# Grouped-query attention: values as the stationary operand, probability sums on GpSimd

### What does this kernel compute?

```python
kv_in = jnp.concatenate([context_hidden, draft_hidden], axis=1)   # 1601 + 64 rows
k = (kv_in @ Wk.T)...   # 4 heads of 128; RMS norm, rotary positions
v = (kv_in @ Wv.T)...   # 4 heads of 128
k = jnp.repeat(k, N_REP, axis=1)   # N_REP = 4
v = jnp.repeat(v, N_REP, axis=1)
scores = jnp.einsum('bhqd,bhkd->bhqk', q, k) * SCALE
probs = jax.nn.softmax(scores, axis=-1)
attn = jnp.einsum('bhqk,bhkd->bhqd', probs, v)
attn = attn.transpose(0, 2, 1, 3).reshape(bsz, draft_len, H * HD)
return attn @ Wo.T
```

### What was edited?

The weighing has the values as the stationary operand and the probabilities of one key head's four query heads (256 columns) as the moving one, so that its result comes out with the head dimension on the partitions, as the output projection needs it. The ones column is gone. GpSimd adds up the probability blocks in `weight_sum`. After the last block two matmuls with a matrix of ones (one for each half of the heads) sum that over the keys and spread the sums over all partitions. VectorE takes reciprocals of the full 128x512 halves and multiplies. The turns by TensorE and the copies by ScalarE are gone.

```diff
             def _(g):
+                    for j, (lo, n) in enumerate(KEYS):
+                        if j == 0:
+                            continue
+                        g.wait_ge(prob_done.sem, prob_done.at(b, j + 1))
+                        if j >= 2:
+                            g.wait_ge(added.sem, added.at(b, j - 1))
+                        total = weight_sum[0:n, :, :].rearrange("p h k -> p (h k)")
+                        so_far = total if j >= 2 else prob[0:n, 0, :, :].rearrange("p i k -> p (i k)")
+                        now = prob[0:n, j % SLOTS, :, :].rearrange("p i k -> p (i k)")
+                        g.tensor_tensor(total, so_far, now, ALU.add).then_inc(added.sem, 1)
...
-                    for m in range(2):
-                        a.wait_ge(attn_turned.sem, attn_turned.at(b, m + 1))
-                        a.copy(attnT[:, 4 * m:4 * m + 4, :],
-                                             turned_ps[m].rearrange("p (i k) -> p i k", i=4)).then_inc(attnT_done.sem, 1)
...
-                        for i in range(PAIRS):
-                            mm = pe.matmul(pv_ps[:, i // 3, i % 3 * 129:i % 3 * 129 + 129], prob[0:n, j % SLOTS, i, :],
-                                           v_sb[0:n, j, i // 2, :], start=(j == 0 and i % 3 == 0),
+                        for g in range(KV):
+                            mm = pe.matmul(pv_ps[:, g // 2, g % 2 * 256:g % 2 * 256 + 256], v_sb[0:n, j, g, :],
+                                           prob[0:n, j % SLOTS, 2 * g:2 * g + 2, :], start=(j == 0 and g % 2 == 0),
                                            stop=(j == len(KEYS) - 1), skip_group_check=True)
                         mm.then_inc(pv_done.sem, 1)
...
+                    pe.wait_ge(added.sem, added.at(b, len(KEYS) - 1))
+                    for half in range(2):
+                        pe.matmul(total_ps[half], K.ones[:, :], weight_sum[:, half, :], start=True,
+                                  stop=True).then_inc(total_done.sem, 1)
                     pe.wait_ge(ctx_loaded.sem, ctx_loaded.at(b + 1))
                     unit(b + 1, 0)
-                    pe.wait_ge(attn_done.sem, attn_done.at(b))
-                    for m in range(2):
-                        for i in range(4):
-                            turn = pe.transpose(turned_ps[m][:, i * P:(i + 1) * P], attn[:, 4 * m + i, :], K.ident[:, :])
-                        turn.then_inc(attn_turned.sem, 1)
                     unit(b + 1, 1)
...
                         if j >= SLOTS:
                             v.wait_ge(pv_done.sem, pv_done.at(b, j - SLOTS + 1))
+                            v.wait_ge(added.sem, added.at(b, max(1, j - SLOTS)))
...
                     v.wait_ge(pv_done.sem, pv_done.at(b, len(KEYS)))
-                    for m in range(3):
-                        heads = min(3, PAIRS - 3 * m)
-                        last = v.reciprocal(inv[:, 3 * m:3 * m + heads],
-                                            pv_ps[:, m, 0:heads * 129].rearrange("p (i d) -> p i d", d=129)[:, :, 128])
-                    last.then_inc(inv_done.sem, 1)
-                    v.wait_ge(inv_done.sem, inv_done.at(b))
-                    for i in range(PAIRS):
-                        last = v.tensor_scalar(attn[:, i, :], pv_ps[:, i // 3, i % 3 * 129:i % 3 * 129 + 128],
-                                               inv[:, i:i + 1], None, ALU.mult)
-                    last.then_inc(attn_done.sem, 1)
+                    for half in range(2):
+                        v.wait_ge(total_done.sem, total_done.at(b, half + 1))
+                        v.reciprocal(inv[:, half, :], total_ps[half]).then_inc(inv_done.sem, 1)
+                    for half in range(2):
+                        v.wait_ge(inv_done.sem, inv_done.at(b, half + 1))
+                        v.tensor_tensor(attnT[:, 4 * half:4 * half + 4, :].rearrange("p i k -> p (i k)"), pv_ps[:, half, :],
+                                        inv[:, half, :], ALU.mult).then_inc(attnT_done.sem, 1)
```

More of the change, by code:

```diff
@@ L1018, in context_gqa @@
         q_low = S.sb("q_low", [P, H, SEQ], BF16)
-        v_sb = S.sb("v", [P, len(KEYS), KV, D + 1])
+        v_sb = S.sb("v", [P, len(KEYS), KV, D])
+        weight_sum = S.sb("weight_sum", [P, 2, 512])
         peaks = S.sb("peaks", [P, len(COLS), PAIRS])
@@ L1024, in context_gqa @@
         prob = S.sb("prob", [P, SLOTS, PAIRS, P])
-        inv = S.sb("inv", [P, PAIRS])
-        attn = prob[:, 0, :, :]
         attnT = prob[:, 1, :, :]
+        inv = prob[:, 0, :, :].rearrange("p (h i) k -> p h (i k)", h=2)
         residual = S.sb("residual", [SEQ, DIM])
@@ L1034, in context_gqa @@
         misc_ps = S.ps("misc_ps", [P, 512])
-        turned_ps = [big_ps[:, 3, :], pv_ps[:, 2, :]]
+        total_ps = [big_ps[:, 3, :], pv_ps[:, 2, :]]
         def value_bank(j):
@@ L1045, in context_gqa @@
         blocks_set = S.sig("blocks_set", per=2)
-        consts_set = S.sig("consts_set", per=4)
-        ones_set = S.sig("ones_set", per=2)
+        consts_set = S.sig("consts_set", per=3)
+        ones_set = S.sig("ones_set")
         paused = S.sig("paused")
@@ L1076, in context_gqa @@
         pv_done = S.sig("pv_done", per=len(KEYS))
-        inv_done = S.sig("inv_done")
-        attn_done = S.sig("attn_done")
-        attn_turned = S.sig("attn_turned", per=2)
+        inv_done = S.sig("inv_done", per=2)
+        added = S.sig("added", per=len(KEYS) - 1)
+        total_done = S.sig("total_done", per=2)
         attnT_done = S.sig("attnT_done", per=2)
@@ L1151, in _ @@
                 g.memset(peak_block[:, :, :], 0.0).then_inc(blocks_set.sem, 1)
-                g.memset(v_sb[:, :, :, D:D + 1], 1.0).then_inc(ones_set.sem, 1)
-                g.wait_ge(ones_set.sem, ones_set.at(0, 1))
                 g.memset(neg_peak[:, :], 0.0).then_inc(ones_set.sem, 1)
@@ L1180, in _ @@
                 a.wait_ge(N.eps_set.sem, N.eps_set.at(0))
-                a.wait_ge(consts_set.sem, consts_set.at(0, 4))
+                a.wait_ge(consts_set.sem, consts_set.at(0, 3))
                 a.wait_ge(loaded.sem, loaded.at(0, LOADS))
@@ L1195, in copy_values @@
                         a.wait_ge(v_done.sem, v_done.at(b, j + 1))
-                        a.copy(v_sb[0:n, j, :, 0:D], value_bank(j)[0:n, :].rearrange("p (g d) -> p g d", g=KV)).then_inc(v_copied.sem, 1)
+                        a.copy(v_sb[0:n, j, :, :], value_bank(j)[0:n, :].rearrange("p (g d) -> p g d", g=KV)).then_inc(v_copied.sem, 1)
                     def power(n):
@@ L1243, in _ @@
                 pe.wait_ge(blocks_set.sem, blocks_set.at(0, 2))
-                pe.wait_ge(ones_set.sem, ones_set.at(0, 2))
+                pe.wait_ge(ones_set.sem, ones_set.at(0, 1))
                 def unit(b, n):
@@ L1403, in _ @@
                 v.wait_ge(loaded.sem, loaded.at(0, LOADS))
-                v.wait_ge(ones_set.sem, ones_set.at(0, 2))
+                v.wait_ge(ones_set.sem, ones_set.at(0, 1))
                 v.wait_ge(blocks_set.sem, blocks_set.at(0, 2))
                 v.tensor_scalar(norm_w[:, 1:2], norm_w[:, 1:2], float(D) ** -0.5, None, ALU.mult).then_inc(consts_set.sem, 1)
-                v.memset(inv[:, :], 0.0).then_inc(consts_set.sem, 1)
-                v.wait_ge(consts_set.sem, consts_set.at(0, 4))
+                v.wait_ge(consts_set.sem, consts_set.at(0, 3))
                 N.statistics(v, 0)
```

### What did one profiled run look like?

How to read it: one execution, slowest core, us unless ns; L and a number is a source line. 1 busy time by engine, 2 the same in 40 slices (tenths; PEclk the granted TensorE clock), 3 DMA queues, 4 the chain that set the end, 5 groups by cost and what they waited for, 6 DMA issues and landing times. The chain is left out here.

```text
span 2308.3 us, 38107 instructions
## 1 busy us (share of the span) xinstructions
PE 1905.4 (83%) x13516; PEld 1241.1 (54%) x13524; DVE 1348.1 (58%) x2621; ACT 975.2 (42%) x1554; POOL 614.2 (27%) x527
## 2 busy tenths in 40 slices
PE   5886987888477776779999999999999999994656
PEld 2554554555355553246658575574856658573434
DVE  7555653566055452486675856758576675863742
ACT  3543564455233331254453635436354453631222
POOL 6122331233033330061240704216060340700110
PEclk9998998999688897889999999999999999997677
DMA  3777365765400004100000000000000000002000
GB/s 113 166 164 176 88 143 129 169 146 126 131 28 7 7 5 168 49 17 29 19 0 28 18 28 18 28 18 0 28 18 28 18 0 28 17 0 59 15 14 21
DMA packets 78463, 130.86 MB, mean 57 GB/s; under 512 B 11537, under 2 KB 70684, under 8 KB 77597
## 3 DMA queue, kind: packets, MB, share of 16 engines
q1 hardware_dynamic: 75198, 122.59, 20.3%
q10 hardware_dynamic: 3168, 6.88, 0.8%
HBM read 106.63 MB, written 22.82 MB: 56 GB/s over the span
## 5 line engine op out<-in xcount | busy, mean ns | idle before, releaser
L1160 POOL TENSOR_TENSOR gqa_by_cos<-gqa_by_cos,gqa_by_sin 128x416 f32<-128x416 f32 (+1 forms) x144 | 176.5, 1225 | 688.0 <-DVE gqa_by_sin L1430 677.3
L1254 PE MATMUL gqa_big_ps<-gqa_weights_ctxT,gqa_weights_wk 128*128 128x416 f32 (+1 forms) x520 | 216.4, 540 | 19.0 <-POOL gqa_neg_peak L1154 11.1
L1456 DVE TENSOR_TENSOR gqa_prob<-gqa_big_ps,gqa_peak_rows 128x512 f32<-128x512 f32 x224 | 152.5, 690 | 134.9 <-PE gqa_big_ps L1314 118.7
L1283 PE MATMUL gqa_pv_ps<-gqa_weights_wv,gqa_weights_ctxT 128*128 128x512 f32 x416 | 203.7, 620 | 24.9 <-ACT gqa_v L1196 24.9
L1327 PEld LDWEIGHTS gqa_pv_ps<-gqa_v,gqa_prob 128*128 128x128 f32 (+1 forms) x1792 | 215.1, 191 | 9.0 <-issue 3.5
L1327 PE MATMUL gqa_pv_ps<-gqa_v,gqa_prob 128*128 128x129 f32 (+1 forms) x1792 | 218.0, 275 | 0.0
L1314 PE MATMUL gqa_big_ps<-gqa_q,gqa_k 128*128 128x256 f32 (+1 forms) x896 | 213.8, 382 | 1.2 <-DVE gqa_peaks L1439 0.6
L1228 ACT ACTIVATE gqa_prob<-gqa_prob 128x1024 f32<-128x1024 f32 x112 | 118.4, 1057 | 227.3 <-DVE gqa_prob L1456 227.3
L1430 DVE SCALAR_TENSOR_TENSOR gqa_by_sin<-gqa_big_ps,gqa_norm_w,gqa_sin 64x416 f32<-64x416 f32 (+2 forms) x288 | 190.5, 662 | 6.7
L1314 PEld LDWEIGHTS gqa_big_ps<-gqa_q,gqa_k 128*128 128x128 f32 (+1 forms) x896 | 154.7, 183 | 35.4 <-DVE gqa_prob L1456 6.9
L1439 DVE TENSOR_REDUCE gqa_peaks<-gqa_big_ps 128x1 f32<-128x416 f32 (+1 forms) x256 | 133.5, 584 | 60.5 <-PE gqa_big_ps L1300 60.5
(11 more groups left out here) (384 smaller groups left out, 3482.0 us busy)
## 6 DMA issues: line engine op xcount, KB each, us to landing
cross_k_stack<-cross_k_spread SPq DMA_DIRECT2D x32, 672.0 KB, 10.6
cross_k_stack<-cross_k_spread SPq DMA_DIRECT2D x32, 528.8 KB, 8.4
gqa_weights_ctxT<-in_ctxT SPq DMA_DIRECT2D x7, 1601.0 KB, 6.3
cross_k_spread<-cross_k_parts SPq DMA_DIRECT2D x24, 448.0 KB, 13.1
cross_k_spread<-cross_k_parts SPq DMA_DIRECT2D x24, 352.5 KB, 2.7
gqa_pos<-in_pos SPq DMA_DIRECT2D x10, 800.5 KB, 4.2
gated_weights_wqk<-in_ctxT SPq DMA_DIRECT2D x4, 1601.0 KB, 9.2
cross_ctxT<-in_ctxT SPq DMA_DIRECT2D x4, 1601.0 KB, 16.7
```

The costliest lines, as they stand in the source:

```text
L1160: g.tensor_tensor(by_cos[:, n % 2, 0:width], by_cos[:, n % 2, 0:width], by_sin[:, n % 2, 0:width], ALU.add).then_inc(summed.sem, 1)
L1254: mm = pe.matmul(big_ps[:, n % 3, 0:hi - lo], wk[:, m, g * D:(g + 1) * D], ctxT[:, m, lo:hi], start=(m == 0), stop=(m == CH - 1))
L1283: mm = pe.matmul(value_bank(j)[0:n, :], ctxT[:, m, lo:lo + n], wv[:, m, :], start=(m == 0), stop=(m == CH - 1))
L1456: v.tensor_tensor(prob[0:n, j % SLOTS, 4 * half:4 * half + 4, :].rearrange("p i k -> p (i k)"), big_ps[0:n, 2 * (j % 2) + half, :], peak_r ...
```

### How fast was the old version?

| | before |
|---|---|
| time, median of 3 runs | 2314.72 us (2313.01 to 2315.48) |
| the profiled execution's own time | 2310.09 us |
| its span | 2308.3 us |
| TensorE (PE) busy | 1905.4 us, 83% |
| VectorE (DVE) busy | 1348.1 us, 58% |
| ScalarE (ACT) busy | 975.2 us, 42% |
| GpSimd (POOL) busy | 614.2 us, 27% |
| weighing, L1327: 1792 matmul records | 218.0 us busy, 275 ns each |
| GpSimd's float32 multiply of 128x416, L1164 | 1,070 ns each |

### Did it help?

Slower: a run takes 2.0% more time than it did.

| | before | after |
|---|---|---|
| time, median of 4 runs each | 2315.06 us | 2359.66 us (2357.82 to 2362.80) |
| ratio, with its 95% interval | 1 | 1.0196 (1.0178 to 1.0214) |
| span of the profiled execution | 2308.3 us | 2358.2 us |
| mean granted clock of TensorE | 0.918 | 0.908 |
| TensorE busy | 1905.4 us | 1926.7 us |

The kernel is 44.6 us slower, 5.6 us for each of the eight batches. The groups of the whole span show the operations that are new: GpSimd's adds and the weighing in its new form (count, busy us, mean ns, idle before).

A forecast was written before the change was run, and what follows sets the result against it. TensorE bounds the key loop, and a chain on VectorE holds up the tail: eight times 4.25 us is 34 us, less 5.6 us from the loop, some 28 us slower, 2343 us, with a range of 2330 to 2362 us.

The forecast's parts named there:

- a reciprocal at 8 ns a column: Tail of each batch: if VectorE's reciprocal cost 8 ns a column, not 6.25, the kernel would be nearer 2357 us.
- The duration of the reciprocal: Tail, VectorE: 25 ns from 4 to 8 columns, 6.25 ns a column, so 512 columns take an estimated 3.35 us.
- the other side: Tail: a long reciprocal streams like the add, 0.69 us; TensorE's 4.6 us sets the tail, about 2305 us; faster, chance 0.09.
- The tail as one chain: Behind the weighing: sum product, two reciprocals, two multiplies and handoffs, 9.3 us, 4.25 us more a batch, 34 us in all.
- The price of TensorE's wait: Tail: TensorE has only about 4.6 us of work to fill the 9.3 us chain; 4.25 us a batch charged.
- The key loop: Grouped-query stage, bound by TensorE: weighing from 1.78 to 1.73 us in 14 steps, 0.7 us off a batch, 5.6 us in all.
- GpSimd's adds: Key loop: an estimated 2.6 us for 1024 columns, fitting the 3.5 us step and ending before the last weighing; counted as nothing.

### Why was the prediction right on the direction, and 17 us short of the time?

It forecast 2343 us within 2330 to 2362 us; 2359.66 us was measured. The main cause of the slowdown is the reciprocal of the spread sums on VectorE: with both reciprocals of a batch replaced by copies of the same shape, and all else left, the kernel took 2301.14 us, 58.5 us less than the changed kernel and 14 us less than the one before. Each batch waits for two of them, 6.48 us one behind the other, and the wait costs twice: the output projection starts 3.6 us later, and then takes 2.6 us longer, because TensorE's clock has fallen meanwhile.

Against the forecast, the clock adds 21.0 us, the trial products 3.2 us (0.40 us a batch, not forecast); the tail, which grew by 3.63 us and not 4.25 us, takes off 5.0 us and the key loop 1.1 us. That makes 18 us, near the 17 us missing. The measured time lies in the stated range, but the range has no term for the clock. The one term in the prediction that came near the measured time, 2357 us for a reciprocal at 8 ns a column, did not happen, so its nearness is luck.

- **The duration of the reciprocal** was worked out from small ones: 178 ns for 4 columns and 203 ns for 8, so 6.25 ns a column and 3.35 us for 512. It measured 3.36 and 3.30 us. A slope from two small shapes held over a factor of 64, and that was luck in part. The same trace had a second row of 8 columns, at 180 ns on the mean (155 to 204), which against the 178 ns for 4 columns gives a slope near nothing and would have spoken for the other side:

```profile
L868 DVE RECIPROCAL cross_inv<-cross_by_query 128x8 f32<-128x8 f32 x16 | 2.5, 180 | 0.1
```

  The prediction took the row with 203 ns and gave no reason for it. In the Trainium skill, "VectorE: DVE Perf Modes", section "First, the fixed hardware budget", the reciprocal is an iterated divide with a repeat count of 8; eight times the 1.04 ns a column of VectorE's multiplies (0.69 us for one of 512 columns, 1.22 us for two in a row) would be 8.3 ns, an estimate. The trace has 6.26 ns, about six times, and the measurement decides.
- **The tail as one chain** (sum product, two reciprocals, two multiplies, 9.3 us from the weighing's end to the output projection's start) was right: 8.93 us. Against the one batch read before, 5.09 us, that is 3.84 us more, where 4.25 us was forecast; against the mean of seven batches, 5.30 us, it is 3.63 us. The chain was 0.4 us shorter than forecast: the two reciprocals took 6.48 us together (forecast 6.7), the multiplies 1.22 us (1.38) and the last handoff 0.06 us (0.2), while the first reciprocal began 1.16 us after the weighing (1.06).
- **The price of TensorE's wait** is the term of the sum that was mis-sized: the prediction saw that TensorE had only 4.6 us of work for the 9.3 us, and charged the wait at its length alone. The wait has a second price. In it the granted clock fell from 1.00 to 0.50, in all eight batches, and the output projection behind it took 6.0 to 6.3 us instead of 3.6 us, 2.6 us a batch or 21 us in all. With five unread matmuls put into the wait and the reciprocals left, the records of the output projection went from 634 back to 379 ns, and the kernel took 2341.91 us. That is close to the forecast of 2343 us, which left the clock out, though in part by luck: its tail cost 0.5 us a batch less than forecast, and its trial products 0.9 us more than in the kernel before (23.59 against 22.71 us).
- **The key loop** was to shrink by 0.7 us a batch, as the weighing's 1.78 us became the score product's 1.73 us. It shrank by 0.84 us (45.04 to 44.20 us), and was bound by TensorE throughout.
- **GpSimd's adds** were counted at nothing: 2.50 us each in a step of 3.46 us, the last one done 1.2 us before the weighing ended. They did stretch VectorE's operations (a copy from 0.23 to 2.06 us, the first angle operation from 1.08 to 2.32 us), but with the adds cut to 8 columns the batch period stayed at 143.27 us.
- **The other side** (a long reciprocal at the rate of the add, 2305 us) did not happen, but its time was near what such a kernel takes: with a copy of the same shape in the reciprocal's place, at 0.69 us, 2301 us was measured, with a tail of 4.71 us where 4.6 us was forecast.

### What carries over to other kernels?

Before per-row factors are spread over a full tile, price the operation that will run on the full tile: here the reciprocal went from 8 columns for each partition to 1024, at 6.26 ns each and on the one path that TensorE waits for. An inverse of positive values that stands on such a path can go to an idle ScalarE as exp(-ln(x)): 1.2 us in place of 3.3 us for 512 columns, and 2302.68 us for the kernel instead of 2359.66 us. And when a change makes TensorE wait for some microseconds, read the granted clock behind the wait, and add to the sum what the next products lose at half the clock.

### What did the runs show of the hardware that was not expected?

- In each of the eight batches of the changed kernel the clock fell to 0.50 during TensorE's wait of 4.15 us, and the products behind it ran at that level for 4.5 us or more. In the kernel before, TensorE idled for 1.0 us in the same place, in the batch whose output projection starts at 1266.39 us, and the clock of that tail was 1.00. But in two of the seven periods there the tail took 5.8 us instead of 5.1 us, at a clock of 0.72 and 0.71, though TensorE idled for only 0.3 us of it. A long wait is thus not the only thing that the clock falls behind, and what brought these two falls is not shown. The tail of one of them:

```profile
1400.00:1406.00 6.00, 5.68 (x20) 3.21 (x18) 2.46 (x11) 1.17 (x2) 0.00 (x0) 0.72 0.00 0
```

- The clock moved the times of the kernel before as well. Its trial products hold a wait of 3.1 us; they took 21.4 us in a batch with a granted clock of 1.00 and 24.5 us in one with 0.86, though the work is the same. In the changed kernel they took 23.1 us in every batch, at 0.93. The windows of the two batches before:

```profile
1185.30:1206.70 21.40, 18.14 (x61) 8.18 (x60) 15.24 (x30) 12.01 (x13) 0.00 (x0) 1.00 0.00 0
1321.20:1345.70 24.50, 21.25 (x61) 9.36 (x60) 15.23 (x30) 12.01 (x13) 0.00 (x0) 0.86 0.00 0
```

  A change of a few tenths of a microsecond a batch can thus be drowned or feigned by where such a fall lands. That this is also what took back 0.48 us a batch in the kernel with the filled wait fits its windows (24.3 us in three of seven batches, at a clock of 0.86 in the one read, against 23.1 us at 0.93 in another), but was not tried by itself.
- A VectorE copy that began behind a GpSimd add did not share with it; it ended when the add had ended:

```profile
1255.15 2.36 POOL L1173 TENSOR_TENSOR gqa_weight_sum<-gqa_weight_sum,gqa_prob 128x1024 f32<-128x1024 f32 x1 [1.09 <-ACT gqa_prob L1237]
...
1255.52 2.06 DVE L1396 COPY gqa_weights_ctxT<-gqa_xnT 128x128 f32<-128x128 f32 x1
```

  The add ends at 1257.51 and the copy at 1257.58, where the copy alone takes 0.23 us. VectorE's adds that read the scores were not lengthened (0.687 us, against 0.691 us before). In the Trainium skill, "Trainium Architecture — The Big Picture", section "What this means for kernel authors", the port that VectorE and GpSimd share is an exclusive lock and not a split of bandwidth; these rows agree.
